# Last group tile by tile, and the threshold of tile 0 searched by ScalarE alone

### Which function is being tuned?

```python
x = x + L0_xattn(layernorm(x), ctx)   # 8 groups x 2 heads, self attention (256 keys) and cross attention (1601 keys);
                                      # layernorm of q and k, softmax, fp8 rounding, then an output projection
x = x + L0_ffn(layernorm(x))          # sum over 8 factors of x @ factor, / sqrt(8), + bias
x = x + L1_xattn(layernorm(x), ctx)   # linear attention: relu features of q and k, num / (den + 1e-8), @ Wo.T
x = x + L1_ffn(layernorm(x))

def L1_ffn(x):
    z = x @ ternary_quant(W_syn).T + b_syn          # 256 x 1024
    thresh = top_k(z, 102)[0][:, -1:]               # the 102nd largest of each row
    hidden = where(z >= thresh, relu(z), 0)
    return layernorm(x + hidden @ ternary_quant(W_out).T + b_out) * gamma + beta
```

### Which lines change?

In the last group the cross units are taken in the order tile 0 (heads 0, 1), tile 1 (heads 0, 1). The loop ends one unit earlier, and what is left of it is written out by hand on each engine, with tile 0's steps of the later stages between tile 1's last units: scores and transposes of tile 1's last unit, its products with the values in two halves, and its projections come between tile 0's norms, factor product, linear attention and last scores. Tile 1 then follows; its evictions behind the transposes are VectorE's, tile 0's ScalarE's. The dummy products of these stages are gone. The sum of the 8 factors goes from GpSimd to VectorE and is split in two.

The search of tile 0 is rewritten. VectorE shifts the bits of z right by 8 and converts them to floats (23 high bits); ScalarE makes 23 rounds of three instructions each, without another engine; it then forms the keys of the low 8 bits with GpSimd, which adds the low bits, and makes 8 more rounds. VectorE puts the two parts of the bound together. The core of the diff, in this order: GpSimd's part of the search (gone), ScalarE's, TensorE's order behind the loop (tile 1's stages behind tile 0's cut), VectorE's end of the search.

```diff
-            def bound_by_bits():
-                    pool.wait_ge(counted, n + 1)
-                    pool.tensor_scalar(step[:, 0:1], count[:, 0:1], N - 2 * TOPK + 1.0, 1 << bit, ALU.is_le, ALU.mult)
-                    pool.drain()
-                    pool.tensor_scalar(bound_bits[:, half:half + 1], step[:, 0:1], found_next[:], None, ALU.add)
-                    pool.drain().then_inc(bound_ready, 1)
...
+            def bits(keys_, less_, n_bits):
+                for n in range(n_bits):
+                    act.activation(compared, keys_, ACT.Sign, bias=less_[:, n % 2, :], accum_out=count[:])
+                    act.drain()
+                    act.activation(side[:], count[:], ACT.Sign, bias=least_col[:])
+                    act.drain()
+                    act.activation(less_[:, (n + 1) % 2, :], side[:], ACT.Identity, bias=less_[:, n % 2, :],
+                                   scale=-2.0 ** (n_bits - 2 - n))
+                    act.drain()
...
             act.wait_ge(keys_ready, 1)
-            for n in range(SCALAR_BITS):
-                act.wait_ge(bound_ready, n + 1)
-                act.activation(compared[0], zw[:, 0, :], ACT.Sign, bias=bound[:], scale=-1.0, accum_out=count[:, 0:1])
-                act.drain().then_inc(counted, 1)
+            bits(keys, less, HIGH_BITS)
+            act.activation(base[:], less[:, HIGH_BITS % 2, :], ACT.Copy, scale=2.0 ** (LOW_BITS + 1))
+            act.drain()
+            act.wait_ge(rows_ready[1], 3)
+            act.activation(keys_below, keys, ACT.Identity, bias=base[:], scale=2.0 ** (LOW_BITS + 1))
+            act.drain().then_inc(below_scaled, 1)
+            act.wait_ge(below_ready, 1)
+            bits(keys_below, less_below, LOW_BITS)
+            act.sem_inc(bound_ready, 1)
...
-            for U in range(STEPS + 1):
+            for U in range(STEPS - 1):
...
+                if U == STEPS - 2:
+                    output_tile(2, 0)
...
+            output_tile(3, 0)
+            scores(STEPS - 1)
+            project_tile(LAST - 1, 0)
+            project_tile(LAST, 0)
+            turn(STEPS - 2, 0)
+            turn(STEPS - 2, 1)
             pe.wait_ge(late_in, 16 * NLATE)
+            turn_tile(0)
+            turn(STEPS - 1, 0)
             pe.wait_ge(fac_ready, 1)
+            by_tokens(0, fac_sb)
+            turn(STEPS - 1, 1)
+            output_tile(2, 1, HALF[0])
+            turn_tile(0)
+            queries(0)
+            output_tile(2, 1, HALF[1])
+            query_features(0)
+            output_tile(3, 1, HALF[0])
+            numerators(0)
+            output_tile(3, 1, HALF[1])
+            turn_tile(0)
+            by_tokens(0, small_sb[:, 1])
+            project_tile(LAST - 1, 1)
+            project_tile(LAST, 1)
+            turn_tile(0)
+            last_scores(0)
+            turn_tile(1)
...
+            last_scores(1)
             for n, s in enumerate((1, 0)):
-                for k in range(TOPK_ROUNDS) if n == 0 else LAST_ROUNDS:
+                for k in range(TOPK_ROUNDS) if n == 0 else []:
...
-            for bit in reversed(range(VALUE_BITS - SCALAR_BITS)):
-                dve.tensor_scalar(compared[1], z[:, 0, :], bound[:], None, ALU.is_ge, ALU.add, accum_out=count[:, 1:2])
...
+            dve.wait_ge(bound_ready, 1)
+            ts(bound[:].bitcast(I32), less[:, HIGH_BITS % 2, :], -1.0, ALU.mult)
+            ts(low_part_bits[:].bitcast(I32), less_below[:, LOW_BITS % 2, :], -1.0, ALU.mult)
+            dve.drain()
+            ts(bound[:].bitcast(I32), bound[:].bitcast(I32), LOW_BITS, ALU.logical_shift_left)
...
             hidden(0, bound[:])
```

More of the change, by code:

```diff
@@ L23 @@
 U32 = mybir.dt.uint32
+I32 = mybir.dt.int32
 ALU = mybir.AluOpType
@@ L76 @@
 BATCH_A = 8
-HALF, TILE = ["half 0", "half 1"], ["tile 0", "tile 1"]
+HALF = ["half 0", "half 1"]
+LAST = NG - 1
 COLS = ["in_blocks", "ln_w", "ln_b", "qln_w", "qxln_w", "kln_w", "kxln_w", "qln_b", "qxln_b", "kln_b", "kxln_b",
@@ L240, in build @@
         bound = sb("bound", [P, 1])
[L241 to L244, removed]
+        least_col, less, less_below = sb("least_col", [P, 1]), sb("less", [P, 2, 1]), sb("less_below", [P, 2, 1])
+        base, low_part_bits = sb("base", [P, 1]), sb("low_part_bits", [P, 1])
+        count, side = sb("count", [P, 1]), sb("side", [P, 1])
+        compared = early[:, 24 * S:24 * S + N // 2].bitcast(BF16)
         yout = xn
@@ L348, in finished_at @@
         def finished_at(U, late):
-            return [(g, h) for g, h, part, after in outputs_at(U) if part not in (HALF[0], TILE[0]) and after == late]
+            return [(g, h) for g, h, part, after in outputs_at(U) if part != HALF[0] and after == late]
         def raw_loads(p):
@@ L456, in round_outputs, with round_tile @@
                 pool.drain()
+            def round_tile(h, s):
+                k = seen.next(fq_ready) - 1
+                tile = slice(s * P, s * P + P)
+                pool.wait_ge(fq_ready, k + 1)
+                pool.tensor_tensor(late_sum, fbf[:, k % 2, tile], fm[:, k % 2, tile], ALU.add)
+                pool.drain()
+                pool.tensor_tensor(catT[:, LAST % 2, h, tile], late_sum, fm[:, k % 2, tile], ALU.subtract).then_inc(cat_ready, 1)
+                pool.drain()
             def ternary_less(w, which):
@@ L749, in _ @@
                 outputs(U, 0)
-                if turns:
+                if U > 0:
                     take_turned(U - 1, 0)
-                if U < STEPS and r not in EXPS_LATE:
+                if U == STEPS - 3:
+                    act.wait_ge(abs_scaled, 1)
+                    ternary(flat(syn_sb), 0, range(2))
+                if U == STEPS - 2:
+                    take_turned(U - 1, 1)
+                if r not in EXPS_LATE:
                     exps(U)
@@ L770, in _ @@
                     weight_squares(G + 3, [[0], [1, 2]][r - 1])
-                if G == NG - 1 and r == 1:
+                if U == STEPS - 3:
+                    ternary(flat(syn_sb), 0, [2])
+                if G == LAST and r == 0:
                     act.wait_ge(syn_in, 16 * 2)
@@ L947, in outputs @@
                         tiles = {HALF[0]: range(0, TT // 2), HALF[1]: range(TT // 2, TT)}.get(part, range(TT))
-                        i = product(pO[:, s0 * P:s1 * P], [(v32[0:tile_rows(t), g % VALUES, t, :],
-                                                            pT_cross[0:tile_rows(t), h - 2, t, s0 * P:s1 * P])
-                                                           for t in tiles], first=part != HALF[1], last=part != HALF[0])
-                        if part not in (HALF[0], TILE[0]):
+                        i = product(pO[:, 0:S], [(v32[0:tile_rows(t), g % VALUES, t, :], pT_cross[0:tile_rows(t), h - 2, t, :])
+                                                 for t in tiles], first=part != HALF[1], last=part != HALF[0])
+                        if part != HALF[0]:
                             pe.wait_ge(diag_ready, 2 * HPG * g + 2 * (h - 2) + ST)
@@ new lines, in output_tile @@
+            def output_tile(h, s, part=None):
+                U = LAST * UNITS + 1 + HPG * s + h - 2
+                if part != HALF[1]:
+                    for b in range(2):
+                        pe.wait_ge(t_free[b], turned_at[U, b])
+                    reuse(o_free)
+                tiles = {HALF[0]: range(0, TT // 2), HALF[1]: range(TT // 2, TT)}.get(part, range(TT))
+                product(pO[:, s * P:s * P + P], [(v32[0:tile_rows(t), LAST % VALUES, t, :],
+                                                  pT_cross[0:tile_rows(t), h - 2, t, s * P:s * P + P])
+                                                 for t in tiles], first=part != HALF[1], last=part != HALF[0])
+                if part != HALF[0]:
+                    pe.wait_ge(diag_ready, 2 * HPG * LAST + U % UNITS)
+                    pe.matmul(pO[:, S + s * P:S + s * P + P], ones[:], diag[:, 2 * (h - 2) + s, :], start=True, stop=True,
+                              skip_group_check=True).then_inc(o_full, 1)
@@ new lines, in project_tile @@
+            def project_tile(g, s):
+                first = g < LAST
+                pe.wait_ge(cat_ready, 4 * LAST if first else 4 * LAST + 4 + 2 * s)
+                pe.wait_ge(w_made, g + 3)
+                bank, free = own[s]
+                if first:
+                    reuse(free)
+                wp_ = w16p[g % 2][:].rearrange("p a (c h) -> p a c h", h=H)
+                lo = 0 if first else H
+                product(bank[:, lo:lo + H], [(catT[:, g % 2, c, s * P:s * P + P], wp_[:, a, c, :])
+                                             for c in range(2 * HPG) for a in range(2)]).then_inc(p_full, 1)
@@ new lines, in turn_tile, with by_tokens @@
+            def turn_tile(s):
+                pe.wait_ge(rows_ready[s], seen.next(rows_ready[s]))
+                reuse(t_free[s])
+                for k in range(KC):
+                    i = pe.transpose(pT[s][:, k * P:k * P + P], xn[:, s, k * P:k * P + P], ident[:])
```

(110 more changed lines are left out.)

376 lines of the change are left out of this document (171 added, 205 removed).

### What did one profiled run look like?

One profiled execution on the slowest core, in us unless ns is written; L12 is line 12 of the kernel. 1 busy time (PEld: TensorE's weight loads), 2 busy tenths in 40 slices (PEclk: granted clock), 3 DMA queues, 4 the chain that ended last, 5 costly groups with the idle time before them and its releaser, 6 DMA issues.

```text
span 632.9 us, 11029 instructions; the slowest of 8 cores (620.6 to 632.9 us)
## 1 busy us (share of the span) xinstructions
PE 536.5 (85%) x3564; PEld 404.5 (64%) x3564; DVE 428.5 (68%) x1211; ACT 377.3 (60%) x714; POOL 300.7 (48%) x566
## 2 busy tenths in 40 slices
PE   0897989988998999999999999999989788867435
PEld 0365868666786887787877777778767747422122
DVE  2947552487678779679688787775678355589466
ACT  1392455567857767867867856865875564055510
POOL 2000145339647646736727727736736335334440
PEclk9995999799999999999999999999999897799869
DMA  8202002000200200200200100100730000000000
GB/s 233 73 2 100 2 16 86 2 2 0 102 1 2 101 1 2 100 1 1 101 2 1 35 2 1 35 1 1 242 134 1 0 2 0 1 0 1 1 0 17
DMA packets 5752, 22.16 MB, mean 35 GB/s; under 512 B 1216, under 2 KB 2368, under 8 KB 4288
## 3 DMA queue, kind: packets, MB, share of 16 engines
q1 hardware_dynamic: 5168, 20.88, 9.5%
q10 hardware_dynamic: 528, 0.59, 0.4%
HBM read 21.21 MB, written 0.26 MB: 34 GB/s over the span
## 4 chain that ended last, share of the span: by engine, by line
issue 29%; PE 22%; POOLq 12%; DVE 10%; ACT 10%; POOL 9%; DVEq 4%; ACTq 3%; DMA 1%; SPq 0%
PE pS L824 8%; PE pM L824 7%; POOL kx L445 4%; ACT xp L638 4%; PE pO L824 4%; DVEq L1280 3%; ACTq L641 2%; POOLq L454 2%; POOLq L456 2%; DVE bnst_k L1266 2%; ACT stage L604 2%; ACT nat L576 2%; DVE w16m L1255 1%; POOLq L488 1%; DMA ident<-ident_in 1%
## 5 line engine op out<-in xcount | busy, mean ns | idle before, releaser
L824 PE MATMUL pO<-pT_cross,v 128*128 128x256 f32 (+3 forms) x442 | 95.8, 369 | 0.0
L435 POOL TENSOR_SCALAR nat<-nat,minus_n,rstd_n 128x128 f32<-128x128 f32 x184 | 86.0, 483 | 4.1 <-issue 4.1
L824 PEld LDWEIGHTS pO<-pT_cross,v 128*128 128x128 f32 (+1 forms) x442 | 78.3, 192 | 8.6
L576 ACT ACTIVATE nat<-pM,gsp 128x256 f32<-128x256 f32 x82 | 36.2, 462 | 69.0 <-PE pM L824 67.2
L824 PE MATMUL pS<-kx,qk 128*128 128x512 f16 (+1 forms) x384 | 70.4, 333 | 5.9 <-POOL kx L445 4.8
L927 PE MATMUL pT<-ident,xp 128*128 128x128 f32 (+1 forms) x480 | 65.9, 277 | 5.3 <-ACT pT_cross L576 4.1
L638 ACT ACTIVATE xp<-pS,nmx,expscale 128x1601 f32<-128x1601 f32 x32 | 54.0, 1688 | 17.9 <-DVE nmx L1177 17.9
L429 POOL TENSOR_TENSOR vare_n<-mv_q,eps_col 128x10 f32<-128x10 f32 x8 | 1.7, 208 | 129.8 <-DVE mv_q L1269 129.8
L824 PEld LDWEIGHTS pS<-kx,qk 128*128 128x128 f16 x384 | 34.7, 98 | 43.3 <-POOL kx L445 6.7
L1279 DVE TENSOR_REDUCE mx<-pS 128x1 f32<-128x1601 f32 x32 | 58.1, 1815 | 5.1 <-PE pS L824 4.9
L927 PEld LDWEIGHTS pT<-ident,xp 128*128 128x128 f32 (+1 forms) x480 | 55.2, 142 | 8.0 <-issue 4.9
(11 more groups left out here) (275 smaller groups left out, 1159.7 us busy)
## 6 DMA issues: line engine op xcount, KB each, us to landing
wraw<-wg SPq DMA_DIRECT2D x8, 1024.0 KB, 4.9
wraw<-wp SPq DMA_DIRECT2D x8, 512.0 KB, 5.7
nat<-factors SPq DMA_DIRECT2D x1, 2048.0 KB, 9.3
nat<-ctx_t SPq DMA_DIRECT2D x2, 800.5 KB, 10.9
w16m<-wsyn SPq DMA_DIRECT2D x1, 1024.0 KB, 6.3
w16m<-wout SPq DMA_DIRECT2D x1, 1024.0 KB, 9.0
stage<-w_small ACTq DMA_DIRECT2D x1, 512.0 KB, 6.7
wraw<-w_small SPq DMA_DIRECT2D x2, 256.0 KB, 9.3
```

The lines of the kernel that those rows point to most:

```text
L435: i = pool.tensor_scalar(rows_[:, r, :], rows_[:, r, :], minus_n[:, r:r + 1], rstd_n[:, r:r + 1], ALU.add, ALU.mult)
L576: return act.activation(o, i, ACT.Copy, scale=scale)
L824: i = pe.matmul(o, a, b, start=first and n == 0, stop=last and n == len(pairs) - 1, skip_group_check=lax)
```

### What were the times without the change?

| | before |
|---|---|
| median of 3 runs | 633.07 us (630.94 to 633.64) |
| profiled execution, time / span of its slowest core | 636.01 us / 632.9 us |
| spans of the other cores | 620.6 to 625.8 us |
| busy PE / DVE / ACT / POOL over the span | 85% / 68% / 60% / 48% |
| 513.2 to 555.5 us: busy PE / DVE / ACT / POOL | 35.98 / 23.81 / 14.82 / 18.80 us of 42.30 us, granted clock 0.84 |
| 555.5 to 604.6 us | 27.34 / 34.05 / 29.16 / 20.86 us of 49.10 us, granted clock 0.92 |
| 604.6 to 621.6 us | 7.90 / 14.62 / 0.59 / 6.45 us of 17.00 us, granted clock 0.74 |

### Faster or slower?

New time over old: 0.9915, so faster.

The kernel got slightly faster: 629.98 us (median of 14 runs) against 634.08 us of the kernel before; the ratio is 0.9915, 95% interval 0.9889 to 0.9941, so 0.6% to 1.1%. 611 us were predicted, with a range from 602 to 621 us.

The account below looks back on a forecast made before the run. Behind its loop the kernel was taken as a chain of short steps waiting on each other, no engine at its peak. Search end 592 plus tail 18 gave 610 us of span; 611 us predicted, 8 times in 10 between 602 and 621 us.

Parts of the forecast that it names:

- tile 0's first norm: Behind the loop: tile 0's chain no longer queues behind tile 1's, so this comes near 496 us instead of 514.97 us.
- from there to the search: Tile 0's chain with half the matrix work, units of tile 1 mixed in: 33 us instead of 41 us, start near 529 us.
- search: Tile 0's threshold: 31 ScalarE rounds in 59 us, about 4 us to join the bits, end near 592 us instead of 621.56 us.
- the rest of the span: Tail behind the search, with tile 1's last product now in it: grows from 11.3 to about 18 us.
- from the span to the time: Last step of the sum: a span of 610 us, and a predicted time of 611 us.
- A round of 1.9 us: Search on ScalarE alone: comparison about 1.24 us plus two one-column steps with drains, about 0.33 us each.
- Tile 1's 13 VectorE rounds: Tile 1's search on VectorE, 35.6 us before: should end by about 588 us, ahead of tile 0's search.
- Tile 1's last product: 5.33 us, hidden before; ScalarE turns tile 1's hidden rows only after 31 rounds, so it falls between bound and tile 0's transposes.

Follow-up runs that it names:

- the short search: The changed kernel with 6 of the 8 low rounds of tile 0's search left out, 12.2 us shorter, threshold to 25 bits only: 629.01 us, ratio 0.9894 to before.

### Why was the prediction wrong?

The direction was right, the size was not: 22 us were forecast (633.07 to 611 us), the kernel gained 4.1 us by its medians (634.08 to 629.98 us) and 5.4 us by the ratio of 0.9915.

The step that failed is tile 0's first norm, forecast near 496 us and measured at 513.04 us on the slowest core. Term by term, measured less forecast: first norm +17.0 us, from there to the search -0.6 us, search +4.9 us, the rest of the span -3.9 us, from the span to the time +0.8 us, in all 18.3 us (629.31 us of the profiled execution against 611 us).

The main cause that the runs show is that work of lower urgency stands in front of tile 0 in the engines' queues at the loop's end, so that both tiles' chains start late. Without ScalarE's rounding of W_syn, GpSimd's subtraction for it and most of VectorE's additions of the factors with their scaling, all else in place, the kernel took 621.39 us instead of 629.98 us, and tile 0's first norm came at 500.3 us instead of 507.8 us (medians over the cores). By these medians it is 7.5 us of the 11.8 us behind the forecast of 496 us. On the slowest core, 17 us behind, the share is smaller: without the side work the slowest core still had its norm at 504.07 us, and what holds it there stays open. The second cause by size is the search itself, 67.92 us instead of 63 us.

Point by point:

- **Tile 0's chain was to queue behind tile 1's no longer, with its first norm near 496 us.** This step failed. Before it came at 514.97 us on the slowest core, and after at 513.04 us; 19 us were counted on and 2 us came. The estimate took the units of the loop as they stood and only moved tile 0 forward. But the change also put ScalarE's rounding ahead of the exponentials of unit 37, tile 0's last of the 40 units, the last group's self-attention products ahead of unit 38's scores, and the factors ahead of tile 0's last rounding on VectorE. The scores of unit 37 start at 470.51 us before and after, so all of the delay lies behind them. The maxima of unit 38 slipped by 11.1 us (474.5 to 485.6 us, medians over the cores) and those of the last unit by 16.1 us (486.5 to 502.6 us).
- I first blamed the self-attention products. Put back behind the scores, they gave unit 38's maxima 5.6 us, and with ScalarE's steps moved later 7.6 us, but the search came at most 0.7 us earlier (with both at 540.0 us against 540.2 us): the same rounding and the same additions then held the next step of tile 0. Only leaving the side work out moved the chain. A part of its price is TensorE's clock: from 480 to 490 us the granted clock was 0.50 with the side work and 1.00 without on the slowest cores (0.77 and 0.93 as medians of the cores), and unit 38's scores took 4.07 and 2.20 us.
- **From the first norm to the search 33 us.** The number came out, 32.44 us, but the 41 us from which it was to fall were a poor core's: before, the stretch took 34.70 us on a core with a granted clock of 1.00 and 40.57 us on the slowest, at 0.83, and the median was 34.7 us. So this step gave the slowest core 8.1 us and a core in its best form some 2.5 us. The prediction did not look at the other cores; that the new order would do away with the poorer form was not argued, so that the number came out is in part luck.
- **A round of 1.9 us, with small steps of 0.33 us each.** Under-sized: the one-column steps take 0.29 us and follow each other after 0.37 us, and a round takes 2.04 us. The search took 67.92 us, not 63 us. The Trainium skill, page "ScalarE: Activation LUTs", section "Rules for kernel authors", budgets about 0.3 us per ACTIVATE with a bias column; the trace agrees with 0.29 us for the step itself.
- **Tile 1's 13 VectorE rounds were to end by about 588 us.** This step failed as well; they end at 611 us on the slowest core. Tile 1 had 29 us to spare in the kernel before (its hidden rows at 582.5 us, tile 0's at 611.7 us, medians) and now ends 2 us ahead of tile 0. To the time it added little by itself, as the search too ends only at 612.57 us, but it would have hidden any better search: with the search made 12.2 us shorter the kernel still took 629.01 us. Tile 1's chain starts behind tile 0's, and in it TensorE waits on handovers. From the start of the search to tile 1's first maxima it was busy 19.71 us of 31.80 us at a granted clock of 0.62, mostly the lower of its levels, 1.2 GHz; the last scores took 6.67 us. With 8 dummy products between the stages and the short search the granted clock was 1.00, the scores took 3.67 us, the stretch 24.65 us and the kernel 621.65 us. The change had removed such products with the old order, and the prediction did not count their loss. The Trainium skill, page "TensorE: Matmul & The Clock Gate", section "What's actually happening", says that the lower level is where TensorE rests and that activity releases it; the trace agrees.
- **Tile 1's last product was to come between the bound and tile 0's transposes, and the tail to grow to about 18 us.** The mechanism was right and the size was too large: 14.10 us after the bound. The product took 3.69 us at a granted clock of 1.00 instead of 5.33 us, which is 1.6 us of the 3.9 us too many; 1.4 us were never in the sum, as 11.3 and 5.33 us make 16.6 us.
- The search by ScalarE alone is a loss in the old order: with it and nothing else of the change the kernel took 645.28 us, 1.0144 of the time before. The search was 2.4 us longer, and the tail 6.1 us, a part of that because TensorE, idle for 29.06 us, then worked at a granted clock of 0.67. What the whole change gained must come from the rest of it, the order by tiles above all; that is a remainder and not a run of its own.

What stays open: what holds tile 0's first norm at 504.07 us when the side work is gone; how much of the side work's price is its place in the queues, its amount, or the clock; and whether it has a place where it costs nothing. No kernel had both the side work out of the way and the dummy products with the full search, so how far the two add up was not measured.

### What carries over to other kernels?

When one part is moved forward, follow it through every queue and ask what else the change puts ahead of it there: side work that was not yet needed cost 8.6 us here where it stood before urgent steps. When one of two chains is made earlier, price the other one too; here the tile that had 29 us to spare became as late as the first. Dummy products that seem to be filler can be what keeps a chain of small products at full clock (1.00 with them and 0.62 without), and they have to be counted when they are removed. And before a stretch of the slowest core is taken as the price of a design, the other cores are worth a look: 40.57 us there, 34.6 or 34.7 us on five of the eight.

### What did the runs show of the hardware?

- Three dependent ScalarE instructions, one over 1024 columns with a sum and two over one column, take 2.04 us in the changed kernel; the two small ones, 0.29 us each, with the drains between them are 0.73 us of it (546.79 to 547.52 us).
- An addition of 128x512 floats on VectorE took between 0.684 and 2.689 us in the changed kernel, and GpSimd's subtractions beside the last of them and the scaling behind it (2.42 us) 2.60 and 2.79 us. By source line (count, then shortest, median and longest in ns):

```profile
L1571 DVE TENSOR_TENSOR wraw<-wraw,nat x6: 684/879/2689, 488.5 to 501.2; 128x512 f32<-128x512 f32 x6
```

  The Trainium skill, page "SBUF — State Buffer", section "SBUF: two separate sides", says that the pair of ports which the two engines share is held for a whole instruction; the spread agrees, though no run took one engine's part away alone.
- TensorE's clock was worth 7 us of a stretch of 32 us in which every product is small and waits for another engine: 31.80 us at a granted clock of 0.62 and 24.65 us at 1.00, with 8 products more. In the kernel before, the same 126 products and what they wait for took 34.70 us on a core at 1.00, 37.5 us on one at 0.91 and 40.57 us on one at 0.83.
